# Transformer block on 8 cores: the argument of the exponential clamped at zero by VectorE in all ten units

**Trace summary.** The page is one execution under the profiler, slowest core; times in us unless marked ns, Lnnn a source line. Parts: engine busy times, 40 slices in busy tenths (PEclk is TensorE's granted clock), DMA queues, the critical chain, the costliest instruction groups (busy, mean ns, idle before and its releaser), DMA issues.

```text
span 96.5 us, 2273 instructions; the slowest of 8 cores (94.4 to 96.5 us)
## 1 busy us (share of the span) xinstructions
PE 79.3 (82%) x866; PEld 68.2 (71%) x866; DVE 74.4 (77%) x170; ACT 62.7 (65%) x111; POOL 56.4 (58%) x68
## 2 busy tenths in 40 slices
PE   0001399999999999999999996991999999999960
PEld 0001189898885899898888875880688988888850
DVE  0439798999999398999639999999979669455460
ACT  5405299969999999999989059130564857676000
POOL 7234705739699946879966890786004402999410
PEclk9999999999999999999999999999589999999999
DMA  2899999899999200000000000000000000000042
GB/s 47 183 200 257 325 319 317 300 372 344 316 285 355 73 7 0 0 0 0 7 0 0 10 0 0 0 7 0 0 0 3 7 0 0 0 0 7 0 145 72
DMA packets 3711, 9.54 MB, mean 99 GB/s; under 512 B 370, under 2 KB 1522, under 8 KB 3188
## 3 DMA queue, kind: packets, MB, share of 16 engines
q1 hardware_dynamic: 3700, 9.40, 31.4%
HBM read 8.87 MB, written 0.52 MB: 97 GB/s over the span
## 4 chain that ended last, share of the span: by engine, by line
PE 70%; DVE 13%; DMA 4%; POOL 4%; issue 4%; SPq 1%; ACT 1%; DVEq 0%; POOLq 0%
PE bank L1077 25%; PE bank L1243 7%; PE bank L1242 7%; PE bank L1046 5%; DMA x_sb<-in_x 4%; PE bank L1087 4%; PE bank L1262 4%; PE bank L1260 4%; PE bank L1209 3%; DVE w L791 3%; PE bank L1008 3%; PE bank L1122 2%; POOL rstd L326 2%; PE bank L1033 2%; PE bank L1023 2%
## 5 line engine op out<-in xcount | busy, mean ns | idle before, releaser
L1046 PE MATMUL bank<-small,n 128*128 128x128 f32 x32 | 6.0, 327 | 11.1 <-ACT n L526 11.1
L336 POOL TENSOR_TENSOR turned<-turned 128x512 f32<-128x512 f32 x10 | 14.6, 1473 | 0.7 <-DVE turned L681 0.7
L1243 PE MATMUL bank<-n_lo,w 128*128 128x256 f16 x64 | 14.1, 273 | 0.0
L1242 PE MATMUL bank<-n_hi,w 128*128 128x256 f16 x64 | 14.1, 273 | 0.0
L342 POOL TENSOR_TENSOR n_lo<-o,n_hi 128x512 f16<-128x512 f32 x7 | 9.7, 1381 | 6.5 <-DVE n_hi L666 6.5
L1046 PEld LDWEIGHTS bank<-small,n 128*128 128x128 f32 x32 | 4.3, 166 | 12.4 <-issue 9.8
L681 DVE TENSOR_TENSOR turned<-bank,rope 128x1024 f32<-128x1024 f32 x10 | 12.1, 1220 | 0.5
L377 POOL TENSOR_TENSOR wa<-n 128x512 f16<-128x512 f32 x7 | 8.7, 1267 | 6.2 <-ACT n L557 6.2
L1077 PE MATMUL bank<-wa_hi,n_hi 128*128 128x256 f16 x80 | 12.0, 273 | 0.0
L1077 PE MATMUL bank<-wa_lo,n_hi 128*128 128x256 f16 x80 | 12.0, 273 | 0.0
L1077 PE MATMUL bank<-wa_hi,n_lo 128*128 128x256 f16 x80 | 12.0, 273 | 0.0
(11 more groups left out here) (123 smaller groups left out, 197.3 us busy)
## 6 DMA issues: line engine op xcount, KB each, us to landing
x_sb<-in_x SPq DMA_DIRECT2D x8, 256.0 KB, 7.2
wf<-in_w_up SPq DMA_DIRECT2D x1, 1024.0 KB, 12.8
wmod<-in_w_mod_b SPq DMA_DIRECT2D x1, 1024.0 KB, 15.4
wf<-in_w_gate SPq DMA_DIRECT2D x1, 1024.0 KB, 18.3
wf<-in_w_down SPq DMA_DIRECT2D x1, 1024.0 KB, 20.3
wa<-in_w_vqg SPq DMA_DIRECT2D x1, 768.0 KB, 9.5
wmod_t<-in_w_mod_a SPq DMA_DIRECT2D x1, 512.0 KB, 6.9
wa<-in_w_k SPq DMA_DIRECT2D x1, 256.0 KB, 8.0
```

Of the source, the lines that this page charges most:

```text
L336: nc.gpsimd.tensor_tensor(pairs(rot[:, u % 2]), pairs(rot[:, u % 2]), pairs(neg[:, u % 2])[:, :, ::-1], ALU.add)\
L1046: last = nc.tensor.transpose(dst[:, c], src[:, c * P:(c + 1) * P], ident)
L1242: nc.tensor.matmul(dst[:, e], w[:, c, ee], h2_hi[:, i, c], start=c == 0, stop=False)
L1243: last = nc.tensor.matmul(dst[:, e], w[:, c, ee], h2_lo[:, i, c], start=False, stop=c == DC - 1)
```

**Timings so far.**

| what | value |
| --- | --- |
| time, median of 3 runs | 99.07 us (99.0 to 109.02) |
| profiled execution | 98.3 us |
| its span, slowest core | 96.5 us (cores 94.4 to 96.5) |
| busy TensorE / VectorE / ScalarE / GpSimd | 79.3 / 74.4 / 62.7 / 56.4 us |
| chain that ended last | TensorE 70%, VectorE 13% |
| Relu of ScalarE, L496, five | 614 to 659 ns each |
| mean matmul of `mean_magnitudes`, L1041 | starts at 49.29 us |
| first masking of the state, L801 | starts at 50.88 us |
| first `gate_num`, L814 | starts at 56.68 us |

**Task.**

```python
q = jax.nn.elu(apply_rope(q)) + 1.0
k = jax.nn.elu(apply_rope(k)) + 1.0
# chunk by chunk
S = S + jnp.einsum('bhtd,bhte->bhde', ki, vi)
Z = Z + ki.sum(axis=2)
num = jnp.einsum('bhtd,bhde->bhte', qi, S)
den = jnp.einsum('bhtd,bhd->bht', qi, Z)[..., None] + 1e-06
out = gi * num / den
```

**Modification.** The five Relus of ScalarE are dropped. VectorE gets `cut_above(5)` to `cut_above(9)` in its list, and `exp(u)` waits for them in every unit.

```diff
-CUT_UNITS = 5
...
             def exp(u):
 
-                if u < CUT_UNITS:
-                    act.wait_ge(below_zero, u + 1)
-                    nc.scalar.activation(neg[:, u % 2], neg[:, u % 2], ACT.Exp).then_inc(exp_made, 1)
-                else:
-                    act.wait_ge(rope_added, u + 1)
-                    nc.scalar.activation(neg[:, u % 2], rot[:, u % 2], ACT.Relu, scale=-1.0).then_inc(minus_below_zero, 1)
-                    act.wait_ge(minus_below_zero, u - CUT_UNITS + 1)
-                    nc.scalar.activation(neg[:, u % 2], neg[:, u % 2], ACT.Exp, scale=-1.0).then_inc(exp_made, 1)
+                act.wait_ge(below_zero, u + 1)
+                nc.scalar.activation(neg[:, u % 2], neg[:, u % 2], ACT.Exp).then_inc(exp_made, 1)
...
             norm_high(7)
+            cut_above(5)
             elu_one(4)
             rotate(6)
             elu_one(5)
+            cut_above(6)
             rotate(7)
             second_columns()
             add_abs()
             scales()
             mask_state(0, 0)
+            cut_above(7)
             elu_one(6)
             mask_state(0, 1)
             elu_one(7)
             rotate(8)
             rotate(9)
+            cut_above(8)
             mask_prefix()
             ternary(0)
+            cut_above(9)
             gate_num(0, 0)
```

More of the change, by code:

```diff
@@ L234, in block_kernel @@
             sem(n) for n in ("n1_turned", "h32_made", "n1_hi_made", "n1_lo_first", "n1_lo_made")]
-        projected, rope_multiplied, rope_added, below_zero, minus_below_zero, exp_made, elu_made = [
-            sem(n) for n in ("projected", "rope_multiplied", "rope_added", "below_zero", "minus_below_zero", "exp_made", "elu_made")]
+        projected, rope_multiplied, rope_added, below_zero, exp_made, elu_made = [
+            sem(n) for n in ("projected", "rope_multiplied", "rope_added", "below_zero", "exp_made", "elu_made")]
         pre_summed, pre_masked = sem("pre_summed"), sem("pre_masked")
```

**Forecast.** VectorE was taken to decide the end behind about 54 us. Its delays, 0.9 + 0.35 + 0.8 + 0.35 + 0.35 = 2.75 us, were taken as 2.6, giving 101.7 us, range 100.7 to 102.5 us.

**After the run.** The edit cost 4.4% of the run time.

The changed kernel takes 103.53 us (median of 4 runs, 103.01 to 111.98) against 99.03 us, a ratio of 1.0437 with a 95% interval of 1.0334 to 1.054: slower by 4.4%. The profiled execution took 103.01 us. The medians count every execution, while the ratios leave out those disturbed by a lower clock on some cores (111.98 us here, 109.02 us before; without them 103.01 to 103.84 us stand against 98.86 to 99.07, and two of the experiments keep two times of four, which are given).

A forecast was written before the change was run, and what follows sets the result against it.

The forecast's parts named there:

- Its direction: The changed kernel slower by 2% or more, chance 0.80; within 2% 0.18, faster 0.02.
- VectorE's delay reaches the end: Behind 54 us VectorE is full and TensorE waits for it, 0.7 and 2.0 us, so its delay reaches the end whole.
- the wait for unit 6, 0.9 us: VectorE stands until 48.5 us for GpSimd's addition, clamps, rotates until 50.0; state sums and masks come 0.9 us later.
- VectorE waits 0.8 us again and clamps for 0.35: Unit 8: GpSimd's sum is there at about 57.1 us, so VectorE waits 0.8 us and clamps for 0.35.
- The whole sum: Delays on VectorE for units 6 to 9: 0.9 + 0.35 + 0.8 + 0.35 + 0.35 = 2.75 us, taken as 2.6.
- 0.35 us for unit 7: Unit 7's clamp puts 0.35 us more ahead of VectorE's pair of rotations, which then runs from 54.05 to 56.3 us.
- Unit 9: Its clamp on VectorE adds 0.35 us.
- some of it may return: GpSimd's additions, 1.26 to 1.75 us beside a busy VectorE, may be shorter beside a waiting one; 2.6 us taken for 2.75.
- The strongest way out: GpSimd speeds up while VectorE stands, waits nearly close; 1.05 us of clamps (units 7 to 9) and half a microsecond's waiting: 100.6 us.

**Why the prediction was wrong.**

Its direction, and that VectorE's delay decides the end, were right; its size was too small: 101.7 us predicted, 103.53 measured, outside the range of 100.7 to 102.5.

**Main cause of the loss.** The clamps of units 8 and 9 stand in VectorE's list ahead of the first gate_num, and bind VectorE to the end of GpSimd's two additions: the first clamp waits for its sum and then stands while the second addition runs. With these two clamps alone given back to ScalarE the kernel took 100.96 us, 1.3% over the kernel before instead of 4.4%, and the stretch of VectorE's list from the clamp of unit 4 to the first gate_num fell from 20.12 to 17.96 us (16.16 to 16.20 before), 2.16 of the 3.96 us added. With all five clamps on VectorE, but these two behind the first two gate_num, the stretch was 17.96 us as well, and the kernel took 101.81 and 102.47 us. In the kernel before, ScalarE waited for those sums, and VectorE worked on gate_num while unit 9 was added.

**Right: VectorE's delay reaches the end.** TensorE waits for VectorE before its last long stretch, 2.0 us before the change and 1.7 us after it; 3.96 us more at the first gate_num became about 4.3 us more in the kernel (4.4% of 99.0). Over the runs the time follows the stretch: with 17.96, 19.0, 19.4, 19.5, 20.1 and 20.3 us of it the kernel was 1.3, 2.8, 3.3, 3.8, 4.4 and 5.1% over the one before, where neighbours are not apart beyond their intervals. (With the two clamps behind the gate_num, where they lengthen what follows the stretch, it was about 2.7% at 17.96 us.)

**Right, a little small: the wait for unit 6, 0.9 us.** Forecast was that VectorE stands until 48.5 us and rotates until 50.0; it stood until 48.60 after 1.16 us of waiting, and the next operation started at 50.08. The first masking of the state came 1.19 us later, forecast 0.9. The mean matmul began at 50.44 us. With unit 6 given back to ScalarE the stretch lost 0.74 us, and two executions took 102.17 and 102.35 us.

**The step that failed: for unit 8, "VectorE waits 0.8 us again and clamps for 0.35".** The wait was 0.57 us and the clamp 1.47, together 1.93 us more from the rotations to the masking of the prefix state where 1.15 was in the sum. (The whole sum was 0.9 + 0.35 + 1.15 + 0.35, less 0.15; measured were 1.19, 0.63, 1.93 and 0.21 us.) With the clamps of units 8 and 9 alone given back, 2.16 us went, where the sum had 1.5 for the two. The clamp of unit 8 was priced at what it costs beside an idle GpSimd. Here the addition of unit 9 was under way, and the clamp ended only after it. With that addition held back until the clamp was done, the clamp took 0.43 us, so it is the addition that makes it long. The kernel did not gain (104.08 us), since the addition then met the ternary instruction, took 2.06 instead of 1.27 us, and the clamp of unit 9 waited 1.16 us for it. The page "SBUF — State Buffer" of the Trainium skill, section "Who interferes with whom", states that a `tensor_scalar` of VectorE in a mode that uses both ports, and a VectorE instruction with two inputs in SBUF beside a GpSimd instruction that reads SBUF, exclude GpSimd for a whole instruction, the one that issues first going ahead. These traces agree as to the durations: 1.47 against 0.43 us for the clamp, 2.06 against 1.27 us for the addition; in which mode the clamp ran they do not show.

**The same error, smaller: 0.35 us for unit 7.** The pair of rotations came 0.63 us later behind the first masking: the clamp, and an `elu_one` that took 0.96 instead of 0.68 us beside GpSimd's addition to the state. That this is the same exclusion was not tried by itself. (Unit 9 cost less than forecast, 0.21 us for 0.35.)

**True, but no gain: "some of it may return".** The prediction saw GpSimd's additions take from 1.26 to 1.75 us, expected shorter ones beside a waiting VectorE, and subtracted 0.15 us. They did get shorter: the pair of units 8 and 9 took 2.49 us instead of 3.49. The 3.49 us were an addition of about 1.27 us and that of unit 9, from 55.6 us on, of 2.26 us, the longest of the ten; VectorE's ternary instruction had started ahead of it, at 55.36. So GpSimd stood, and it had time: it was idle for 2.84 us afterwards. In the changed kernel the addition of unit 9 started ahead of VectorE's clamp, and VectorE stood, which decides the end. So about a microsecond moved from the engine with slack to the one without, and belonged on the side of the loss.

**Left out: TensorE's clock.** From the first gate_num to the end the slowest core took 0.81 us more (40.63 against 39.82), 0.46 of it up to the next masking of the state. The masking of the prefix state came so late that TensorE stood for 2.2 us. Windows of that core in the changed kernel (start and end, length, busy time and count of TensorE, its weight loads, VectorE, ScalarE and GpSimd, then the granted clock, DMA share and GB/s):

```profile
58.00:60.00 2.00, 0.83 (x32) 0.77 (x32) 2.00 (x3) 0.63 (x1) 0.63 (x1) 0.86 0.00 0
60.00:62.00 2.00, 2.00 (x17) 1.37 (x11) 2.00 (x10) 0.00 (x0) 0.00 (x0) 0.50 0.00 0
62.00:64.00 2.00, 1.75 (x21) 1.26 (x23) 2.00 (x4) 0.84 (x2) 0.00 (x0) 0.78 0.00 0
```

The clock falls to half, from 2.4 to 1.2 GHz, behind that idle time, and the value projection then takes from 60.08 to 63.13 us; VectorE waits 0.45 us for what follows it. In the kernel before there was no fall at this place on the slowest core, where the granted clock from 56 to 62 us is 1.00. The page "TensorE: Matmul & The Clock Gate" of the Trainium skill, section "HAM oscillation — how this bites in real kernels", tells of a kernel in which TensorE waits between groups of matmuls, the clock falls, and the next group starts slow. The trace agrees on three cores of this execution and not on the other five: TensorE waited 2.2 us for the prefix state on all eight, the clock fell behind it on three (3.82 to 4.01 us from gate_num to the next masking), and stayed at 1.00 on five (3.49 to 3.50 us). So the fall is not certain. An execution of the changed kernel in which no core had a mean clock below 0.983 still took 103.23 us, and how much of the loss the clock makes in the median is open.

**The strongest way out, that GpSimd speeds up and 1.05 us of clamps remain,** which would have given 100.6 us, did not come. The addition of unit 6, whose start ran beside VectorE's `elu_one` of unit 5, took 1.71 us and kept VectorE waiting for 1.16 us; where the additions did get shorter, for units 8 and 9, the clamp got longer.

**Unit 5, which the sum leaves out.** Its clamp and the `elu_one` behind it (1.64 us instead of 0.69) brought the rotation of unit 6 1.25 us later (44.62 - 40.45 against 43.44 - 40.52 us behind the clamp of unit 4). In the changed kernel this hardly counts, as VectorE waits for unit 6 afterwards anyway. With unit 6 given back to ScalarE it shows: the first masking of the state is still 0.45 us later than in the kernel before (10.81 against 10.36).

**Still open.** With units 8 and 9 on ScalarE the stretch is 1.8 us longer than before: 1.19 us up to the first masking of the state, for units 5 and 6 together, and 0.63 for unit 7. Neither unit 5 nor unit 7 was tried alone.

**What to carry to other kernels.**

An operation that reads what another engine has just made is priced by its place in its engine's list, not by its length: ask when its input is ready, what stands behind it, and who does useful work meanwhile if it is given to the engine that has slack. The same five clamps on the same engine gave 103.53 us, and 101.82 with two of them (units 6 and 8) placed later. And where VectorE and GpSimd both work in SBUF, look for rows of one form with two durations (0.42 and 1.47, 1.27 and 2.06 us): here that was one engine standing while the other ran, booked as busy time. Turning the order round only moved the loss; it went where VectorE got work that GpSimd's addition did not lengthen, as gate_num did here (its instructions took the same 0.16, 0.41 and 0.24 us beside the addition as without it).

**What was not expected of the hardware.**

- A clamp of 128x512 f32 took 0.42 us, and 1.47 us beside an addition of GpSimd. It was no sharing of a rate: GpSimd's two additions beside it took 2.49 us, as if alone, and the clamp ended 0.3 us behind them (57.44 + 1.47 = 58.91 against 58.62).
- Holding GpSimd back did not help: the clamp fell by 1.04 us, the addition of unit 9 grew by 0.8 us, and VectorE's stretch from the clamp of unit 4 to the first gate_num went from 20.1 to 20.3 us.
- TensorE's clock is not the same on all cores of one execution. In the kernel before, three cores had a mean granted clock of 0.995 to 1.000 and needed 38.46 to 38.66 us from the first gate_num to the end; the five at 0.982 needed 39.66 to 39.98. The fall between 66 and 72 us thus costs about 1.2 us. A fall costs less at another place: in the changed kernel core 3 had one from 60 to 66 us alone and needed 38.97 us. The two views below are of the kernel before, core 7, with a fall, and core 0, without, though TensorE had even less to do on core 0 from 66 to 68 us (0.45 us of work against 0.62).

```profile
66.00:68.00 2.00, 0.62 (x3) 0.54 (x4) 2.00 (x9) 0.00 (x0) 0.71 (x1) 0.87 0.00 0
68.00:70.00 2.00, 1.86 (x8) 1.31 (x7) 1.93 (x4) 1.45 (x4) 0.00 (x0) 0.50 0.00 0
```

```profile
66.00:68.00 2.00, 0.45 (x3) 0.33 (x4) 2.00 (x9) 0.00 (x0) 0.88 (x1) 1.00 0.00 0
68.00:70.00 2.00, 1.65 (x9) 1.34 (x10) 1.93 (x4) 1.60 (x5) 0.00 (x0) 1.00 0.00 0
```
